# Weights' turns and register loads moved, the bias products split off, and the stage lists of a whole layer merged in a new order

## What was changed

The list `sort in` is split in three: `weights in` (the two turns of the weights, and a new stage `look up` in which TensorE, ScalarE and VectorE read the first eight pairs' table entries into registers), `sort in` (the two turns of the sorted rows) and `second bias`. The number of a product, and with it its slot in the ring of eight, follows the order in which the sums take the products, not the order of the merged list. All lists are merged in a new order. The new lists shift the numbers in MERGE: in the new string 23 and 24 are `weights in` of passes 2 and 3, 27 and 28 `sort in`, 31 and 32 `second bias`, 35 and 36 `fetches`, 39 and 40 `ups`, 43 and 44 `weighs`, 19 and 20 `route`, 72 the second chain, 47 `stores` and 51 `give back` of pass 2. In the old one 23 and 24 are `sort in`, 27 and 28 `fetches`, 31 and 32 `ups`, 35 and 36 `weighs`, 64 the second chain.

```diff
+def weights_in(f):
+    return [("turn", "w", f, 0), ("turn", "w", f, 1), ("look up", f)]
+
+
 def sort_in(f):
-    return [("turn", "S", f, 0), ("turn", "S", f, 1), ("turn", "w", f, 0), ("bias2", f, 0), ("turn", "w", f, 1),
-            ("bias2", f, 1)]
+    return [("turn", "S", f, 0), ("turn", "S", f, 1)]
+
+
+def second_bias(f):
+    return [("bias2", f, 0), ("bias2", f, 1)]
...
 MERGE = """
...
-    64 66 64*3 19 64*2 66 64*2 19 64*2 19 64 66 64 19 64*3 19 64*4 27 19 64 27 64 27*2 64*2 66 64 66 64 66 19
-    64*4 23*2 64 23 64 23 64 31 64 23 31 64 27 23 31 27 64 31 35 64 31 64 27 35 31 64 31 64 27 35 31 64 31 64 27
...
-    31 39 20 31 20*2 31*2 20 35 31 35 39 31 35 39 31 35 28 31 28 20 35 28*2 39 24*2 43 24 32*2 24 28 32*2 28 32
-    24 32 28 24 28 36 32 36 43 32 36 43 45 32 45 32 36 28 32*2 36 28 32*2 36 28 32*2 36 28 32*2 36 28 32*2 36 28
...
+    79 74 82 81 74*2 82 74*2 82*2 79 74 82 79 82 70 13 72*3 14 72 13 72*3 14 74 72*7 19 74 72*8 74 72*3 19 74
+    72*2 19 74 72*2 19 72*2 19 72*5 19 72 35*2 72 35 72 35 72*3 23 74 72 74 23 74 72 23 19 72*12 27 72 27 72 31
+    72 39 72 39*2 35 72 39 35 72 39*2 35 72 31 76 35 43 76 43 39 43 84 83 39*2 85 43 83 35 85 84 85 86 85 87 85
...
+    43 39*2 35 47 43 39*2 35 43 20 39*2 47 43 39*2 43 39 28 47 28 39 43 36*2 39 43 36*2 24*3 47 32*2 51 40*2 36
...
-    state_no, prod_no = order("state"), order("prod")
+    state_no = order("state")
+    prod_no = {("prod", t, a, i): (t * 4 + a) * BLK + BLK - 1 - i for t in range(NT) for a in range(4) for i in range(BLK)}
...
+                elif kind == "look up":
+                    f = s[1]
+                    pe.wait_ge(tab_ready, f + 1)
+                    tiles = loaded(PE_ENGINE, some(tab[:, f % 2, 0, :], 0), BLK - 1)
+                    experts = loaded(PE_ENGINE, some(tab[:, f % 2, 1, :], 0), NE - 1)
                 elif kind == "up":
...
-                        pe.wait_ge(tab_ready, f + 1)
-                    if k % LOADED == 0:
+                    if k and k % LOADED == 0:
                         tiles = loaded(PE_ENGINE, some(tab[:, f % 2, 0, :], k), BLK - 1)
...
+                elif kind == "look up":
+                    f = s[1]
+                    dve.wait_ge(tab_ready, f + 1)
+                    tiles = loaded(DVE_ENGINE, some(tab[:, f % 2, 0, :], 0), BLK - 1)
+                    columns = loaded(DVE_ENGINE, some(tab[:, f % 2, 2, :], 0), BLK * NV - 1)
                 elif kind == "weigh":
                     f, k = s[1:]
                     kk = f * NK + k
                     if k == 0:
-                        dve.wait_ge(tab_ready, f + 1)
                         for n in range(2):
                             wait_used(dve, ("bias2", f, n))
-                    if k % LOADED == 0:
+                    if k and k % LOADED == 0:
                         tiles = loaded(DVE_ENGINE, some(tab[:, f % 2, 0, :], k), BLK - 1)
                         columns = loaded(DVE_ENGINE, some(tab[:, f % 2, 2, :], k), BLK * NV - 1)
```

More of the change, by code:

```diff
@@ L172, in lists @@
         **{f"route {f}": route(f) for f in range(NQ)},
+        **{f"weights in {f}": weights_in(f) for f in range(NQ)},
         **{f"sort in {f}": sort_in(f) for f in range(NQ)},
+        **{f"second bias {f}": second_bias(f) for f in range(NQ)},
         **{f"fetches {f}": fetches(f) for f in range(NQ)},
@@ L196 @@
 MERGE = """
[L197 to L211, removed]
@@ L212 @@
-    66 67 60 62 66 70 60*2 62 69 60 62 69 58 60 62 60 58 60 56 67 56 58 60 56 71 60 56 58 66 71 70 66 71 73 72
-    71 66 74 72 71 66 73 74 66*2 74 66*2 74 66 71 74 66 60 71 60 13 60 74 13 66 60*5 74 60 66 62 64 14 64*4 14
-    64 66 64*3 19 64*2 66 64*2 19 64*2 19 64 66 64 19 64*3 19 64*4 27 19 64 27 64 27*2 64*2 66 64 66 64 66 19
-    64*4 23*2 64 23 64 23 64 31 64 23 31 64 27 23 31 27 64 31 35 64 31 64 27 35 31 64 31 64 27 35 31 64 31 64 27
-    35 31 64 31 64 27 35 31 64 31 64 27 35 31 64 31 64 27 35 31 64 31 64 27 35 31 64 31 64 27 35 31 39 64 31 64
@@ L217 @@
-    27 35 31 64 31 64 27 35 31 39 64 31 64 27 35 31 64 31 68 27 35 68 39 31 76 75 31*2 75 27 77 35 27 77 76 77
-    78 79 77 78 77 80 79 77 80 77 15 80*2 15 80 31 80 35 39 80 31 16 31*2 27 31 35 16 31 27 31 20 31 27 20 35*2
-    31 39 20 31 20*2 31*2 20 35 31 35 39 31 35 39 31 35 28 31 28 20 35 28*2 39 24*2 43 24 32*2 24 28 32*2 28 32
-    24 32 28 24 28 36 32 36 43 32 36 43 45 32 45 32 36 28 32*2 36 28 32*2 36 28 32*2 36 28 32*2 36 28 32*2 36 28
-    32 40 32 36 28 32*2 36 28 32 40 32 36 28 32*2 36 28 32 40 32 36 28 32*2 36 28 32 40 32 36 28 32*2 36 28 32
@@ L222 @@
-    40 32 36 28 32*2 36 40 32*2 36 32*2 36 40 32 36 32 36 40 44*2 46 44 46
+    1 2 0*2 1*2 2 1 2 3 5 4 5 2 5*2 3 5*4 4 5*6 6 5 6 5 6*2 5 6*11 5*2 6 9 6*2 9 3 6 7 10 3 7 4 10 7*2 17 7*2 4
+    17*2 7*3 17 7 17 7*3 33*4 17 8 21*3 17 7*2 8 7 8*2 7 25*2 29*2 7 8 37 7 37 11 8 33 37 33 41 8 37 8 11 33 8
+    37*2 41 8 33 8 37 41 8*2 37*2 41 8 33 37*2 41 8 37 33 37 41 8 33 8 37 8*2 37 33 41 37 12 37 41 37 33 37 41
+    37 33 12 37 45 41 37 33 18 37*2 33 37 41*2 37 45 33 37 41 37 33 37 45 41 18 33 37 18 37 41 18 37 33 18 37 45
@@ new lines @@
+    37 33 37*2 33 41*2 37 18 45 33 37 41 37 41 37*2 45 41 37*2 41 37*2 45 41 18 22 37 41 22 34 45 22 34*3 26*2
+    49 30*2 38*3 34 42 38 34 38 42 38*2 34 42 38*2 34 42 38*2 34 49 38 49 38 34 55 38 34 56 55 34 42*2 38 56 55
+    42 56 38 55*5 34 55*3 56*8 38 59 38*3 42*2 34 46 38 59 42 38 34 38 42 38 46 59 38 34*2 38*3 42*2 46 61 65 67
+    34 61 34 61 38 65 38 67 42 61 38*2 34 42 38 46 61 65 38 67 34 42 61 38*2 34 42 61 38 46 65 38 67 34 42 61 38
+    42 38 46 61 65 38 67 42 61 38 61 38 65 42 61 38 67 46 61 38 65 61 67 42 63 65 63 38 67 42 46 63 67*2 63*2 67
@@ new lines @@
+    63*2 50 67*2 63 67 63*2 67 63 67 63 67 63 67*2 63 67 69 63*2 67 69 73 67 73 67 69 73 67 69 65 63 67 63 65 67
+    63 67*2 50 65 67 63 67 50 65 58 67*2 57 67*2 58 73 67*2 58 73 69 58 57 73 71 57 71 58*2 73 57 58 71 58 57
+    58*3 57*6 71 60 71*3 60 71 73 60 71 73*2 62 66 71*4 62 71*3 62 66 71*3 62 71*3 62 66 71*2 62 71*3 62 66 71*2
+    62 71*2 62 66 68 62*2 66 64 71*2 62 71 62 66 68 62 66 73 64 71 68 73 64 71 68 73 71 64 71 73 68 64 71 68 73
+    64 73 71 68 71 68 64 71 64 73 71 68 71 68 73 71*2 68 71 64 68 73 71*2 68 71 64 68 71 73 68 71 68 64 71 68 73
@@ new lines @@
+    71*2 64 68 71 73 68 64 73 66 71 68 64*3 66 71 68 71 73 66 71 68 74 66 71 74 68 74 71 64 68 64 71 68 71 74 75
+    64 68 64 68 75 68 74 75 78 68 77 70 68*2 70 77 68 70 68 74 70 68*2 74 68 79 78 79 74 79 80 81 79 74*2 80 82
+    79 74 82 81 74*2 82 74*2 82*2 79 74 82 79 82 70 13 72*3 14 72 13 72*3 14 74 72*7 19 74 72*8 74 72*3 19 74
+    72*2 19 74 72*2 19 72*2 19 72*5 19 72 35*2 72 35 72 35 72*3 23 74 72 74 23 74 72 23 19 72*12 27 72 27 72 31
+    72 39 72 39*2 35 72 39 35 72 39*2 35 72 31 76 35 43 76 43 39 43 84 83 39*2 85 43 83 35 85 84 85 86 85 87 85
@@ new lines @@
+    88 86 85 87 85 88 15 39 88 15 35 88 39 88 43 39 88 39 88 35 43 39 16 39 43 39*2 35 43 39 16 39 35 43 20 39*2
+    35 47 39*2 35 43*2 20*2 39 35 47 39 43 20*2 39*2 35 39*2 35 39 43 35 43 20 39 47 39 35 43 39 47 43 39*2 35
+    43 39*2 35 47 43 39*2 35 43 20 39*2 47 43 39*2 43 39 28 47 28 39 43 36*2 39 43 36*2 24*3 47 32*2 51 40*2 36
+    40 44 36 40*2 44 40 36 40 44 40 36 40 44 40 36 40 44 40 36 40 44 51 40 36 53 51 40 44 53 40*2 44 36 40 36 40
+    44 40 48 36 40 44 40 36 40 44 40 48 36 40 44 40 36 40 44 40 48 36 40 44 40 36 40 44 40 48 36 40 44 40 36 40
@@ L223 @@
+    44 40 48 36 40 44 40 36 40 44 40 48 40 44 40*2 44 40 48 40 44 40 44 48 52*2 54 52 54
 """
@@ L1022, in _ @@
                     act.activation(sq, sq, ACT.Square).then_inc(squared_act, 1)
+                elif kind == "look up":
+                    f = s[1]
+                    act.wait_ge(tab_ready, f + 1)
+                    bias = loaded(ACT_ENGINE, some(tab[:, f % 2, 1, :], 0), NE - 1)
                 elif kind == "up":
@@ L1025, in _ @@
                     kk = f * NK + k
-                    if k == 0:
-                        act.wait_ge(tab_ready, f + 1)
-                    if k % LOADED == 0:
+                    if k and k % LOADED == 0:
                         bias = loaded(ACT_ENGINE, some(tab[:, f % 2, 1, :], k), NE - 1)
```

## What the kernel has to compute

```python
x = x + attn_a(layernorm(x))      # two layer norms, relu^2 attention against 512 fixed keys
x = x + ffn(layernorm(x))         # top-2 of 8 experts
x = x + attn_b(layernorm(x))      # gated delta rule, a chain over the sequence
x = x + ffn(layernorm(x))

def ffn(x):                       # x: 2048 rows of 128, float32
    h = mod(int(x[:, 0] + x[:, 1]), 8)         # experts h and h + 1
    for e in range(8):
        w = any([h, mod(h + 1, 8)] == e) / 2
        acc += w[:, None] * (relu(x @ W1[e] + b1[e]) @ W2[e] + b2[e])   # 128 -> 512 -> 128
```

## The kernel as it stood

| | |
|---|---|
| time, median of 3 runs | 635.16 us (628.85 to 637.15) |
| the profiled execution's own time, its span | 631.72 us, 630.0 us |
| TensorE matmuls busy | 478.1 us (76%) |
| VectorE busy | 350.2 us (56%) |
| ScalarE busy | 221.4 us (35%) |
| GpSimd busy | 192.3 us (31%) |
| mean granted TensorE clock | 0.833 |
| all ups, all downs on TensorE (736 matmuls each) | 109.3 us / 107.6 us |

### Profiler output for the unedited kernel

One profiled execution on the slowest core, in us unless ns is written; L12 is line 12 of the kernel. 1 busy time (PEld: TensorE's weight loads), 2 busy tenths in 40 slices (PEclk: granted clock), 3 DMA queues, 4 the chain that ended last, 5 costly groups with the idle time before them and its releaser, 6 DMA issues.

```text
span 630.0 us, 13515 instructions
## 1 busy us (share of the span) xinstructions
PE 478.1 (76%) x4910; PEld 391.4 (62%) x4910; DVE 350.2 (56%) x736; ACT 221.4 (35%) x630; POOL 192.3 (31%) x202
## 2 busy tenths in 40 slices
PE   2886378985998689595468986975599998678980
PEld 1122037984877579563357885844488898667980
DVE  4799820373146978769999599687101244502110
ACT  2676234652465313233121140012254503234550
POOL 5543600033320330825334063525000151440004
PEclk9997777998799889898555797985589999678995
DMA  5300313444333200100000000001222301154522
GB/s 168 72 1 1 105 29 85 132 134 142 97 84 93 71 26 14 35 2 2 1 2 2 3 1 0 2 2 55 83 85 85 98 18 56 46 164 126 164 72 67
DMA packets 31638, 38.20 MB, mean 61 GB/s; under 512 B 4267, under 2 KB 17750, under 8 KB 31574
## 3 DMA queue, kind: packets, MB, share of 16 engines
q1 hardware_dynamic: 29526, 33.15, 18.3%
q0 software_dynamic: 2048, 4.20, 2.3%
HBM read 32.09 MB, written 5.24 MB: 59 GB/s over the span
## 4 chain that ended last, share of the span: by engine, by line
PE 43%; DVE 26%; issue 14%; POOL 6%; ACT 4%; DMA 4%; DVEq 1%; SPq 1%; ACTq 0%; POOLq 0%
PE ZB L836 8%; PE YB L850 7%; PE WB L881 7%; PE CB L906 5%; PE WB L927 4%; POOL acc L695 3%; PE WB L737 2%; DVE ring L1144 2%; DVE rr L1375 2%; PE ZB L788 2%; DVE FN L1133 2%; PE WB L817 1%; PE WB L861 1%; PE WB L798 1%; DVE ring L1345 1%
## 5 line engine op out<-in xcount | busy, mean ns | idle before, releaser
L1034 ACT ACTIVATE hidM<-ZB,b_cols 128x128 f32<-128x128 f32 x368 | 105.0, 369 | 129.5 <-PE ZB L836 129.4
L1276 DVE SCALAR_TENSOR_TENSOR acc<-YB,wt,acc 128x128 f32 x92 | 32.1, 349 | 184.5 <-PE YB L850 115.3
L850 PE MATMUL YB<-w,hidM 128*128 x736 | 107.6, 293 | 20.2 <-DVE acc L1276 14.4
L836 PE MATMUL ZB<-xT,w 128*128 x736 | 109.3, 297 | 5.7 <-issue 2.5
L850 PEld LDWEIGHTS YB<-w,hidM 128*128 128x128 f32 x736 | 96.1, 204 | 26.3 <-issue 25.5
L836 PEld LDWEIGHTS ZB<-xT,w 128*128 128x128 f32 x736 | 99.5, 210 | 8.9 <-issue 8.1
L881 PE MATMUL WB<-ident,ring 128*128 128x128 f32 x512 | 76.5, 310 | 12.4 <-POOL ring L704 12.4
L881 PEld LDWEIGHTS WB<-ident,ring 128*128 128x128 f32 x512 | 70.3, 220 | 14.2 <-POOL ring L704 13.2
L906 PE MATMUL CB<-ST,unfolded 32*32 32x8 f32 x2016 | 51.5, 203 | 33.3 <-ACT ST L1073 33.2
L906 PEld LDWEIGHTS CB<-ST,unfolded 32*32 32x32 f32 x2016 | 39.9, 140 | 54.2 <-ACT ST L1073 46.4
L704 POOL TENSOR_TENSOR ring<-qkvb,kt 128x512 f32<-128x512 f32 x24 | 36.3, 1520 | 86.6 <-ACT kt L1048 38.0
(11 more groups left out here) (167 smaller groups left out, 617.3 us busy)
## 6 DMA issues: line engine op xcount, KB each, us to landing
w<-in_L_ffn_W SPq DMA_DIRECT2D x100, 256.0 KB, 2.7
acc<-by_pos SPq DMA_DIRECT2D x8, 256.0 KB, 3.4
done_by_pos<-acc SPq DMA_DIRECT2D x32, 64.0 KB, 1.5
X<-in_L_attn_a_residual SPq DMA_DIRECT2D x8, 128.0 KB, 2.9
out<-X SPq DMA_DIRECT2D x8, 128.0 KB, 2.3
by_pos<-FN,pos POOLq DMA_INDIRECT x32, 2.3
acc<-done_by_pos,pos POOLq DMA_INDIRECT x32, 2.6
unfolded<-in_L_attn_a_w_fc SPq DMA_DIRECT2D x1, 64.0 KB
```

What stands on the lines that cost most here:

```text
L836: last = pe.matmul(ZB[kk % 2][:, c * P:(c + 1) * P], w1[:, kk % W1_SLOTS, c * P:(c + 1) * P], tile, start=True, stop=True)
L850: last = pe.matmul(YB[kk % 2][:, 0:C], hidM[:, kk % 2, c, :], w2[:, bass.ds(experts[k % LOADED], 1), c, :], start=(c == 0), stop=(c == FC ...
L1034: last = act.activation(hidM[:, kk % 2, c, :], ZB[kk % 2][:, c * P:(c + 1) * P], ACT.Relu, bias=b1_cols[:, bass.ds(bias[k % LOADED], 1), c])
L1276: dve.scalar_tensor_tensor(out=sums, in0=YB[kk % 2][:, 0:C], scalar=weight, in1=sums, op0=ALU.mult, op1=ALU.add).then_inc(y_used, 1)
```

## Expected

The prediction took TensorE to set the pace in the second layer's third and fourth passes. From 635.16 us it took 6 us (third pass) and 4.5 us (fourth), giving 624.5 us, 8 times in 10 between 609 and 640 us.

## Timing with the edit

Change in run time: -6.5%.

The kernel takes 589.32 us (median of 4 runs, 588.91 to 590.16) against 632.0 us before (now 4 runs, 628.3 to 637.15) on the same chip: a ratio of 0.9352, 95% interval [0.9301, 0.9403]. The profiled execution has a span of 588.4 us, 41.6 us less than the one before; its mean granted clock, 0.835, is as it was (0.833).

The account below looks back on a forecast made before the run.

Parts of the forecast that it names:

- only as a risk: Rival: lists merged anew everywhere, TensorE's half clock spreads over 40 us more work, 20 us lost, about 645 us; slower: 0.12.
- that TensorE sets the pace there: Second layer's third and fourth feed-forward passes: TensorE executes ups, downs and state chain back to back, setting the pace.
- eight hops moved out of the pairs: Third pass: twelve chain steps instead of four in the wait for sorted rows; eight of 0.41 us leave, 3.3 us.
- that the first two passes count for nothing: First two passes save similar pieces but feed a stretch with VectorE busy 28.90 of 30 us; nothing counted.
- the 6 us of the third pass: Third pass: chain steps 3.3 us, two turns put ahead of the wait 2.0 us, evacuation gaps about 0.7 us.
- the second bias product, put behind the first pairs: Third pass: the second bias goes behind the first pairs, which moves work but removes none.
- the fourth pass: Fourth pass: loads and turns made earlier give back 2.9 us of TensorE idling and some 1.6 us of turns: 4.5 us.
- the 2.93 us stall: Fourth pass: TensorE idles 2.93 us for VectorE's first weighing, which begins 1.65 us after the last bias copy for register loads.
- the half clock spreading: Everywhere: TensorE's half clock (0.50) might spread over 40 us more of its work, losing 20 us; slower by over 2%: 0.12.

Follow-up runs that it names:

- the moves alone: Old merged order with only the weights' turns, first register loads and two bias products at their new places, against the kernel before: 626.51 us against 631.25, ratio 0.9929.

## Looking back

### Why the prediction was wrong

The direction was right and the size was not: about 10 us were forecast, about 42 were measured, and 589.32 us lies below the forecast range of 609 to 640 us.

**The main cause is the new order of all the lists, not the moves of single stages on which the forecast was built.** With the new order and the moves undone the kernel took 593.59 us; with the moves alone and the old order it took 626.51 us, against 631.25 us before. The forecast took the new order into account only as a risk. Two things carry the order's 37 us. The second chain starts earlier, by 23.7 us in the two traces; with the new order only up to the third pass's route the kernel took 615.82 us. And more of its hops run one after the other, 0.73 us apart, instead of one between every two pieces (an up or a down) of the third pass, 1.43 to 1.49 us apart; with the new order only behind the third pass's route it took 617.72 us. Put back into the old order between the third pass's route and the turns of the fourth pass's sorted rows alone, the new kernel took 613.57 us instead of 589.32, though a wait of TensorE of 9.3 us for the third route's hits, 1.8 us in the old kernel and at most 1.3 in the new one, is part of that.

**Failed: that TensorE sets the pace there and a hop costs its 0.41 us.** The forecast priced eight hops moved out of the pairs by TensorE's busy time, 3.3 us. Both the number and the price were too low. Counted in the two lists of stages, 59 of the 63 hops stand ahead of the third pass's first up, 37 before, so 22 were moved. And a hop that waits behind a piece delays the chain, and the reads of the states, the fourth route and the fourth pass all stand behind the chain, while the third pass's pairs can be done while those run. The chain's own length fell from 82.4 us to 58.5; 8.7 us of the 23.9 are given back while the pairs share TensorE with the reads. How much reaches the end depends on what follows: with only the old kernel's stages from the third pass's first up to the fourth pass's load put in the new order, which sets nearly all those hops ahead of the pairs, the chain fell to 65.8 us and the kernel only from 631.01 us to 623.89. The forecast read TensorE's full rows as a throughput limit, when the order on TensorE was what held up the longest chain.

The Trainium skill's page Perfetto Trace Analysis, section Optimization Strategies, gives as the goal, in general, to keep the matmul engine as highly utilized as possible. Over the whole kernel the traces agree: TensorE's busy share rose from 76% to 79%. In the second chain's stretch it went the other way: the share fell from 76% to 69%, and the stretch became 24 us shorter.

**Failed: that the first two passes count for nothing because VectorE is full behind them.** In these runs the full engine did not absorb an earlier start. What it waits for comes earlier, and the full stretch moves as a block. With the new order only up to the second pass's first turn, the kernel took 619.47 us against 631.01 (ratio 0.9852), and in the trace the first chain, the second chain and the third route all start 12.7 to 13.1 us earlier than in the trace before, which is a late one among those of the old order. After the whole change VectorE is busy 81.91 of 90 us in the first chain's stretch, 77.31 before, and that chain starts 19.9 us earlier (278.7 to 258.8). The earlier start comes from the order: with the moves alone the third route starts only 2.8 us earlier, within the spread of the traces. What in the order of the first part brings it stays open.

**Failed: the 6 us of the third pass.** The turns ahead of the wait brought nothing by themselves: with the moves alone the pass's first up came 31.3 us after its route's start, 31.8 before, and its first weighing 45.6 us after it, 40.5 before. The forecast took the second bias product, put behind the first pairs, to remove no work and cost none. But the first weighing needs the copies of both bias products: it started 0.35 us after the second copy's end (466.26 against 465.91), and TensorE's next down stood idle 1.58 us for it. The chain steps in the wait were rightly seen, but they were counted too few and priced by TensorE's time.

**Right in size, only partly in its reason: the fourth pass.** 4.5 us were forecast for register loads and turns made earlier and for the stall behind them. With the moves alone the time from the copy of the fourth pass's turned rows to the end fell from 71.6 us to 66.3, the whole kernel by 4.7 us (ratio 0.9929), and in the final trace the first weighing waits for the down product only. But the forecast put the 2.93 us stall down to the loads, and these explain at most the 1.65 us between the last bias copy and the first weighing. That copy itself came late, behind the pass's fourth up, and the moves put both bias products ahead of the first up, which the forecast did not count. No run takes the loads, the turns and the bias products apart. One trace does not show the gain: in the new kernel put back between the third route and the fourth turns, which has the moves, that time is 70.8 us.

**Did not happen on the whole: the half clock spreading.** The mean granted clock was 0.835 against 0.833. It fell in the second chain's stretch, 0.74 to 0.53, and rose to 0.98 in the stretch behind it, from 0.87.

**Parts that do not add up.** The moves alone gave 0.7%; the new order alone gave 1.5% up to the second pass's first turn, 0.55% from there to the third route and 2.0% behind that route: 4.8% in sum, and together 6.5%. With the new order only between the second pass's first turn and the third route, the second chain started 18.3 us earlier, but the old list behind it let TensorE wait 9.3 us for the third route's hits with the next hop behind that wait, and only 0.55% reached the end. An earlier start is worth what the order behind it lets through. The traces show a spread too: kernels with the same order up to there copied the second pass's turned rows at 151.5 to 156.9 us, so a difference below some 5 us between two single traces, as the last 2.7 us in the table of times or the gain of the fourth pass, is no evidence by itself.

### What to carry to other kernels

Where every engine goes through one merged order, look for the longest chain of small dependent steps and ask what stands between two of its steps: work that can be done later delays the chain each time, even if the engine looks well used. Here a piece of 1.09 us between two hops lengthened the step from 0.73 us to about 1.46. Price an interleaved step by how much it delays what depends on it, not by its busy time. And do not write off an earlier start because the engine behind it is full: the full stretch shifted here. What took gains away in these runs was a wait on something else, as the 9.3 us for the third route's hits, and such a wait has a row. Before moving a piece of work back, look for all that waits for it: the second bias product, moved behind the pairs, held up the first weighing.

### What the runs showed of the hardware that was not expected

TensorE's granted clock was down to 0.53 over the 56.20 us of the second chain's stretch, near the lower of its two levels, 1.2 GHz. There it ran the chain almost alone (976 of 1045 matmuls), in bursts of 0.41 us with gaps of about 0.32 us. The first up behind such bursts took 2.07 us for eight matmuls (at 440.71), one 8 us later took 1.06 (at 449.09). The kernel gained all the same: the stretch of chain and pairs together, from the chain's first copy to the fourth turns, went from 141.7 us to 127.6.

A read of table entries into registers took 0.60 us on VectorE, twice in a row ahead of the fourth pass's first weighing.
